# A WKV recurrence and a routed feed-forward layer on one core: another beginning and another order on SyncE and GpSimd

**Profiler page.** One profiled execution on the slowest core, in us unless ns is written; L12 is line 12 of the kernel. 1 busy time (PEld: TensorE's weight loads), 2 busy tenths in 40 slices (PEclk: granted clock), 3 DMA queues, 4 the chain that ended last, 5 costly groups with the idle time before them and its releaser, 6 DMA issues.

```text
span 1930.5 us, 39003 instructions
## 1 busy us (share of the span) xinstructions
PE 1828.7 (95%) x11226; PEld 1009.2 (52%) x11226; DVE 1755.7 (91%) x4152; ACT 1625.0 (84%) x3353; POOL 1554.3 (81%) x1417
## 2 busy tenths in 40 slices
PE   3199999999999999999999999999999999999999
PEld 2155555555555555555555555555555555555554
DVE  6899999999999999999989999989999999999982
ACT  5788888889888889889888888888988888988852
POOL 1688888878888888888878888878888888888870
PEclk9599999999999999999999999999999999999999
DMA  9377887787777788678778778778778878877742
GB/s 240 93 168 184 177 198 181 182 186 186 178 189 187 181 182 189 180 186 198 182 171 201 181 173 198 185 173 193 185 176 192 193 175 185 200 180 184 173 96 66
DMA packets 461351, 343.79 MB, mean 178 GB/s; under 512 B 295080, under 2 KB 427176, under 8 KB 461104
## 3 DMA queue, kind: packets, MB, share of 16 engines
q1 hardware_dynamic: 461104, 340.96, 74.2%
HBM read 139.50 MB, written 67.11 MB: 107 GB/s over the span
## 4 chain that ended last, share of the span: by engine, by line
PE 47%; SPq 18%; DVE 17%; DMA 10%; issue 6%; POOL 2%; ACT 1%; DVEq 0%; POOLq 0%
PE out_ps L601 11%; PE out_ps L602 11%; PE out_ps L603 11%; DMA x_parts<-x_half 9%; SPq L317 7%; SPq L308 6%; SPq L301 3%; PE yx_ps L577 3%; DVE v_t L712 3%; DVE q_ps L736 2%; DVE xb L753 2%; DVE den L746 2%; PE hl_ps L585 2%; DVE p_ps L736 2%; POOL ek L372 2%
## 5 line engine op out<-in xcount | busy, mean ns | idle before, releaser
L601 PE MATMUL out_ps<-w_hi,x_parts 128*128 128x512 f16 x2048 | 777.6, 380 | 0.0
L602 PE MATMUL out_ps<-w_lo,x_parts 128*128 128x512 f16 x2048 | 777.6, 380 | 0.0
L603 PE MATMUL out_ps<-w_hi,x_parts 128*128 128x512 f16 x2048 | 777.4, 380 | 0.0
L372 POOL TENSOR_TENSOR ek<-e_t,grow 128x512 f32<-128x512 f32 x256 | 326.6, 1276 | 215.1 <-DVE e_t L712 215.1
L736 DVE TENSOR_TENSOR_SCAN q_ps<-own_ps,ek 128x255 f32<-128x255 f32 x512 | 327.2, 682 | 73.5 <-POOL ek L372 67.8
L380 POOL TENSOR_TENSOR ekv<-ek,v_t 128x512 f32<-128x512 f32 x256 | 325.9, 1273 | 52.4 <-DVE v_t L712 33.3
L400 POOL TENSOR_TENSOR y_t<-num,den 128x510 f32<-128x510 f32 x256 | 325.3, 1271 | 31.8 <-ACT den L499 12.8
L603 PEld LDWEIGHTS out_ps<-w_hi,x_parts 128*128 128x128 f16 x2048 | 200.2, 98 | 242.2 <-issue 0.6
L601 PEld LDWEIGHTS out_ps<-w_hi,x_parts 128*128 128x128 f16 x2048 | 200.4, 98 | 191.8 <-issue 0.6
L602 PEld LDWEIGHTS out_ps<-w_lo,x_parts 128*128 128x128 f16 x2048 | 200.3, 98 | 186.4 <-issue 0.5
L406 POOL TENSOR_TENSOR x_half<-xn,x_half 128x1024 f16<-128x1024 f32 x128 | 273.4, 2136 | 18.2 <-ACT x_half L491 18.2
(11 more groups left out here) (120 smaller groups left out, 3372.4 us busy)
## 6 DMA issues: line engine op xcount, KB each, us to landing
xb<-in_x_dram SPq DMA_DIRECT2D x128, 512.0 KB, 5.0
ctx_sb<-in_ctx_dram SPq DMA_DIRECT2D x256, 256.0 KB, 6.8
e_quad<-e_nat SPq DMA_DIRECT2D x1024, 64.0 KB, 2.0
out_dram<-xb SPq DMA_DIRECT2D x128, 512.0 KB, 3.0
x_parts<-x_half SPq DMA_TRANSPOSE x256, 3.9
xb<-in_L_ffn_W_dram SPq DMA_DIRECT2D x1, 2048.0 KB, 9.5
xn<-in_L_ffn_W_dram SPq DMA_DIRECT2D x1, 1024.0 KB, 11.7
x_parts<-in_L_ffn_W_dram SPq DMA_DIRECT2D x1, 1024.0 KB, 13.7
```

Source lines behind the costliest of these rows:

```text
L372: nc.gpsimd.tensor_tensor(ek[:, i], e_t[:, i], grow[:, 2 * q:2 * q + 2, :], ALU.mult).then_inc(S["ek_ready"], 1)
L601: nc.tensor.matmul(out_ps[o][:, :], x_hi[:, j, k, :], w_hi[:, k, at], start=(k == 0), stop=False)
L602: nc.tensor.matmul(out_ps[o][:, :], x_hi[:, j, k, :], w_lo[:, k, at], start=False, stop=False)
L603: nc.tensor.matmul(out_ps[o][:, :], x_lo[:, j, k, :], w_hi[:, k, at], start=False, stop=False)
```

**Old kernel.**

| What | Value |
|---|---|
| median of 3 runs (lowest to highest) | 1937.36 us (1936.59 to 1939.32) |
| profiled execution, its own time | 1932.35 us |
| span of the profile | 1930.5 us |
| PE, DVE, ACT, POOL busy over the span | 95%, 91%, 84%, 81% |
| PE busy between 400 and 1000 us | 589.03 us of 600 |
| PE busy between 0 and 100 us | 23.5 us, at a granted clock of 0.50 to 1.00 |
| mean of POOL products of the quotient (L400), 256 of them | 1271 ns |
| DMA share of 16 engines, 400 to 1000 us | 0.77 |

**Computes.**

```python
def wkv_step(carry, kv):                       # along T = 256, for 64 sequences and 1024 channels
    p, q, o = carry                            # numerator, denominator, running maximum
    no = max(o, u + k); A = exp(o - no); E = exp(u + k - no)
    y = (A * p + E * v) / (A * q + E)
    no2 = max(w + o, k); A2 = exp(w + o - no2); E2 = exp(k - no2)
    return (A2 * p + E2 * v, A2 * q + E2, no2), y

x = x + scan(wkv_step, k=layernorm(x), v=ctx)  # x, ctx: (64, 256, 1024) f32
t = layernorm(x)
out = t @ W.T                                  # W: (1024, 1024)
probs = softmax(t @ gate_w.T)                  # 8 experts, the best 2 renormalised, times 16
lora = sum over experts of wmat * ((t @ A[e].T) @ B[e].T)   # rank 16
x = x + out + lora
```

**Patch.** At the beginning, all 21 weight groups move from the end of step -1 and the head of step 0 into the four quarters of step 0, behind each quarter's recurrence work (6, 6, 7 and 2 groups). They rotate over five PSUM banks instead of three. Every third low part (7 of 21) is computed by GpSimd from a copy in SBUF that ScalarE writes additionally. SyncE loads the second part of W and the small matrices ahead of the rest of W, and VectorE takes their maxima in that order. Half of the first `move_e` is issued by ScalarE. TensorE and SyncE wait for the split weights at step 1. In every step, SyncE issues the transposes of tile 1 ahead of the loads of x and ctx, and `move_e` ahead of the second load of x. GpSimd computes the low part of tile 0 (`rest_x`) ahead of the quotient in quarter 2, and that of tile 1 at the end of quarter 3 instead of behind the first quotient of the next step.

```diff
--- before.py
+++ after.py
         W_GROUPS = CH * 2
         SETUP = W_GROUPS + 2 + 1 + 2
-        set_banks = [out_ps[0], out_ps[1], hl_ps]
+        set_banks = [out_ps[0], out_ps[1], hl_ps, yx_ps[0], yx_ps[1]]
+        BANKS = len(set_banks)
+        by_pool = [n for n in range(SETUP) if n % 3 == 1]
+        by_vector = [n for n in range(SETUP) if n % 3 != 1]
+        low_stage = x_half[:, 1].rearrange("p m h -> p (m h)").bitcast(F32).rearrange("p (m n) -> p m n", m=2)
+
...
+        def wait_for_weights(eng):
+
+            eng.wait_ge(S["low_by_vector"], len(by_vector))
+            eng.wait_ge(S["low_by_pool"], len(by_pool))
...
@@ -257,15 +274,16 @@
             for o in range(2):
                 chunks = slice(HC * o, HC * o + HC)
                 group([b_stage[:, t].rearrange("p e r -> p (e r)") for t in range(CH)[chunks]], sc[:, 1:2],
-                      b_hi[:, :].rearrange("k (p t) -> k t p", t=CH)[:, chunks],
-                      b_lo[:, :].rearrange("k (p t) -> k t p", t=CH)[:, chunks])
+                      b_hi[:, :].rearrange("k (p t) -> k p t", t=CH)[:, :, chunks],
+                      b_lo[:, :].rearrange("k (p t) -> k p t", t=CH)[:, :, chunks])
             return groups
         def set_now(s, q):
             if s.loop is not None:
                 return range(0)
-            return {(-1, 3): range(0, 9), (0, 0): range(9, 15), (0, 1): range(15, SETUP)}.get((s.number, q), range(0))
+            return {(0, 0): range(0, 6), (0, 1): range(6, 12), (0, 2): range(12, 19),
+                    (0, 3): range(19, SETUP)}.get((s.number, q), range(0))
...
-                row += stage.shape[1]
+            first_row = [sum(stage.shape[1] for stage in w_stages[:n]) for n in range(len(w_stages))]
+
+            def load_w(n):
+                stage = w_stages[n]
+                sp.dma_start(stage, W_v[:, first_row[n]:first_row[n] + stage.shape[1]]).then_inc(w_loaded[n], 16)
+
+            load_w(1)
             sp.dma_start(a_stage, A.rearrange("e r h -> (e r) h")).then_inc(S["lora_loaded"], 16)
             sp.dma_start(gate_stage[0:NE], gate_w).then_inc(S["lora_loaded"], 16)
             sp.dma_start(b_rows[:, :, :],
                          B.rearrange("e (p t) r -> p e (t r)", t=CH)).then_inc(S["lora_loaded"], 16)
+            load_w(0)
+            load_w(2)
             def store(b, j):
...
-            def move_e(b):
+            def move_e(b, blocks=range(QUADS)):
                 wait(sp, S["exp_ready"], b.count(2, 2))
-                for a in range(QUADS):
+                for a in blocks:
                     for g in range(QUADS):
...
@@ -320,18 +343,18 @@
                 if s.ago(3).real:
                     store(s.ago(3), 1)
                 if s.loop is None and s.number == 1:
-                    sp.wait_ge(S["set_split"], SETUP)
+                    wait_for_weights(sp)
+                if s.ago(2).real:
+                    turn_x(s.ago(2), 1)
                 if s.ago(-2).real:
                     load_x(s.ago(-2), 0)
                 if s.ago(-1).real:
                     wait(sp, S["v_turned"], s.count(PAIRS, 0))
                     load_ctx(s.ago(-1))
-                if s.ago(2).real:
-                    turn_x(s.ago(2), 1)
+                if s.ago(-1).real:
+                    move_e(s.ago(-1))
                 if s.ago(-2).real:
                     load_x(s.ago(-2), 1)
-                if s.ago(-1).real:
-                    move_e(s.ago(-1))
                 if s.ago(1).real:
                     turn_x(s.ago(1), 0)
                 if s.ago(2).real:
@@ -339,8 +362,8 @@
             load_ctx(Batch(None, 0, NB))
+            move_e(Batch(None, 0, NB), range(2))
             load_x(Batch(None, 1, NB), 0)
-            move_e(Batch(None, 0, NB))
             load_x(Batch(None, 1, NB), 1)
...
@@ -355,12 +378,11 @@
             pool.wait_ge(S["ident_ready"], 1)
             nc.gpsimd.affine_select(out=ident[:, :], in_=ident[:, :], compare_op=ALU.not_equal, fill=1.0, base=0,
                                     pattern=[[-1, P]], channel_multiplier=1).then_inc(S["ident_ready"], 1)
-            pool.wait_ge(S["maxed"], 1 + len(w_stages) + 3)
-            nc.gpsimd.partition_all_reduce(largest_all[:, :], largest[:, :], P, MAX).then_inc(S["max_ready"], 1)
-
             pool.wait_ge(S["lora_loaded"], 16 * 3)
             nc.gpsimd.tensor_copy(b_stage[:, :, :, :].rearrange("p t e r -> p e t r"),
                                   b_rows[:, :, :].rearrange("p e (t r) -> p e t r", t=CH)).then_inc(S["b_sorted"], 1)
+            pool.wait_ge(S["maxed"], 1 + len(w_stages) + 3)
+            nc.gpsimd.partition_all_reduce(largest_all[:, :], largest[:, :], P, MAX).then_inc(S["max_ready"], 1)
             def keys(b, q):
...
+            def low_weights(s, q):
+
+                for n in set_now(s, q):
+                    if n in by_pool:
+                        _, _, _, hi, lo = set_parts()[n]
+                        pool.wait_ge(S["set_copied"], by_pool.index(n) + 1)
+                        pool.wait_ge(S["set_high"], n + 1)
+                        nc.gpsimd.tensor_tensor(lo, staged_view(n), hi, ALU.subtract).then_inc(S["low_by_pool"], 1)
+
             def rest_x(b, j):
                 wait(pool, S["half_ready"], b.count(2, j + 1))
...
@@ -407,16 +438,17 @@
             def step(s):
                 for q in range(PAIRS):
+                    if q == 2 and s.ago(1).real:
+                        rest_x(s.ago(1), 0)
                     last = (s, q - 1) if q else (s.ago(1), PAIRS - 1)
                     if last[0].real:
                         quotient(*last)
-                    if q == 0 and s.ago(2).real:
-                        rest_x(s.ago(2), 1)
-                    if q == 2 and s.ago(1).real:
-                        rest_x(s.ago(1), 0)
                     coming = (s, q + 1) if q < PAIRS - 1 else (s.ago(-1), 0)
                     if coming[0].real:
                         keys(*coming)
+                    low_weights(s, q)
+                    if q == 3 and s.ago(1).real:
+                        rest_x(s.ago(1), 1)
             steps(pool, step)
...
@@ -440,6 +472,10 @@
                     if n == 0:
                         act.wait_ge(S["scales"], 1)
                     act.wait_ge(S["set_turned"], n + 1)
+                    if n in by_pool:
+                        if by_pool.index(n) >= 2:
+                            act.wait_ge(S["low_by_pool"], by_pool.index(n) - 1)
+                        nc.scalar.activation(staged_view(n), src, ACT.Copy, scale=scl).then_inc(S["set_copied"], 1)
                     nc.scalar.activation(dst, src, ACT.Copy, scale=scl).then_inc(S["set_high"], 1)
...
@@ -469,6 +505,15 @@
                 ln_weights(S["ln1_step"], st, b, n + 2, 10)
                 nc.scalar.activation(dst, src, ACT.Exp, scale=st[:, 3:4],
                                      bias=st[:, 4:5]).then_inc(S["exp_ready"], 1)
+
+            def move_half_e(b):
+
+                act.wait_ge(S["exp_ready"], b.count(2, 2))
+                for a in range(2, QUADS):
+                    for g in range(QUADS):
+                        act.dma_start(e_quad[a * Q:a * Q + Q, b.slot(2)].rearrange("i (j g) c -> i j g c", j=J)[:, :, g],
+                                      e_nat[g * Q:g * Q + Q].rearrange("i j (a c) -> i j a c", a=QUADS)[:, :, a]
+                                      ).then_inc(e_moved[b.slot(2)], 16)
             def second_norm(b, j):
...
                 wait(act, S["xn_ready"], b.count(2, j + 1))
+                if b.loop is None and b.number == 0 and j == 1:
+                    act.wait_ge(S["low_by_pool"], len(by_pool))
                 wait(act, x_moved[j], b.ago(1).count(32, 32))
                 nc.scalar.activation(x_half[:, j, 0, :], xn[:, j, :], ACT.Copy).then_inc(S["half_ready"], 1)
...
@@ -517,7 +564,6 @@
                     j = q // 2
                     if s.loop is None and s.number == -1 and q == 3:
                         tables()
-                    high_weights(s, q)
                     if q % 2 and ffn.real:
                         wait(act, S["hwt_turned"], ffn.count(2, j + 1))
                         wait(act, S["out_summed"], ffn.count(4, 2 * j))
@@ -525,11 +571,14 @@
                     last = (s, q - 1) if q else (s.ago(1), PAIRS - 1)
                     if last[0].real:
                         reciprocal(*last)
+                    high_weights(s, q)
                     if ffn.real and q % 2 == 0:
                         weigh(ffn, j)
                     if q == 0 and s.ago(-1).real:
                         first_norm(s.ago(-1), 1)
+                        if s.loop is None and s.number == -1:
+                            move_half_e(s.ago(-1))
                     if q in (1, 2) and s.ago(1).real:
                         second_norm(s.ago(1), q - 1)
...
                         pe.wait_ge(S["lora_loaded"], 16 * 3)
-                    if n >= len(set_banks):
```

(48 more changed lines are left out.)

**Forecast.** TensorE was taken to set the pace from about 100 us on, and VectorE's batch 0 to hold up the start before that. Beginning 12 plus loop 8 made 20 us: 1937 to 1917 us, range 1900 to 1932.

**After the run.** Run time went up by 2.6%.

The changed kernel takes 1987.2 us (1985.19 to 1989.09) against 1936.97 us for the kernel before (1935.88 to 1939.32): a ratio of 1.0257, 95% interval 1.024 to 1.0275, so 50 us slower.

The account below looks back on a forecast made before the run.

Parts of the forecast that it names:

- 1.3 us for the low part of tile 0: Beginning: tile 0's low part no longer stands behind a GpSimd quotient, bringing the first product forward by 1.3 us.
- The stated way to the slower side: Loop: tile 0's transposes land 0.5 us later in 64 steps, costing 32 us, giving 1957 us; slower: chance 0.10.
- SyncE's order: Loop: tile 1's transposes ahead of the loads and earlier moves save 8 of TensorE's 14.5 us of x_parts waits.
- The beginning: Before the loop: recurrence first, fewer splits on VectorE and more banks bring the first product forward 10 to 13 us.
- putting the recurrence ahead of the splits: Beginning: VectorE, ready at 29.09 us, turns first keys at 37.46 behind nine weight groups; recurrence first returns up to 8 us.

**Why the prediction was wrong.**

The prediction was 1917 us (1900 to 1932), a gain of 20 us; measured were 1987.2 us, a loss of 50.

**The main cause, and the step that failed.** The change lets GpSimd compute the low part of tile 1 at the end of quarter 3, and that puts 2.14 us of work ahead of the last quotient of the batch in the recurrence, which in the kernel before came first. TensorE turns that quotient's y in the middle of quarter 0 of the next step. Before, the quotient ended 0.93 us ahead of the turn in the median; pushed back by 2.14 us, it ends behind it, and TensorE, which sets the pace, stalls in nearly every step: 59.8 us in 54 waits between 130 and 1850 us, 1.1 us each. Counted from the start of one matmul to the next the stall costs 1.27 us, which is what the two numbers leave (2.14 - 0.93 = 1.21, and 0.05 from the quotient's end to the turn). In the whole execution 57 stalls make 72 us; less the 6.65 us that the beginning gained and the 14.5 us of waits for the transposes that went away, this is close to the measured loss. The prediction looked at GpSimd's reordering only for what it brings forward (1.3 us for the low part of tile 0) and never asked what the other half pushes back: that cost stood in its sum at nothing. With tile 1's low part alone put back, the kernel took 1921.93 us instead of 1987.2; with it left where it is and TensorE turning that half of y two chunks later, 1910.73 us. These two runs from opposite sides show the cause. The second run had 72 us of stalls to win back by this count, and took 76 us less.

**The stated way to the slower side was another one.** It named tile 0's transposes, landing 0.5 us later behind a load of x in each step and so making the kernel 20 us slower. They did take longer, 5.28 us in the median from the first issue to the last landing of the pair instead of 4.49. But with SyncE's old order put back and the rest changed, the kernel still took 1987.16 us, and TensorE had no waits for the transposes in the loop of the changed kernel. SyncE's order is not what cost the time.

**The beginning.** Forecast was that the recurrence first, fewer splits on VectorE and more banks would bring the first product forward by 10 to 13 us, and GpSimd's early low part of tile 0 by 1.3; the sum took 12. Batch 1 did start 9.5 us earlier (67.74 instead of 77.24 us), but the first product came only 6.65 us earlier in the changed kernel (91.97 instead of 98.62); in the five other kernels with the new beginning it came 7.7 to 10.9 us earlier. The two largest of these six gains, 10.2 and 10.9 us, belong to the two kernels with SyncE's old order; with one profile each that is a hint, no more, that SyncE's new order holds up the first transposes. The return from putting the recurrence ahead of the splits was 4.9 us, not up to 8, as VectorE then waited 3.92 us for the moves of the keys. And a head start in front of the loop is not yet a gain at its end: with the new beginning alone the kernel was 3.8 us faster, while its profiled run had started its products 10.9 us earlier.

**SyncE's order.** Forecast was that the transposes of tile 1 ahead of the loads would save 8 us of the 14.5 us that TensorE waited for `x_parts`. With the new beginning and GpSimd's old order the kernel took 1934.19 us with SyncE's old order and 1925.06 us with its new one, and TensorE's waits for `x_parts` were 26.0 and 14.5 us; so this term was right in direction and near in size (9 us). SyncE's issues in one step of the changed kernel:

```profile
1044.51 4.83 SPq L340 DMA_TRANSPOSE x_parts<-x_half  x2
1049.45 0.53 SPq L320 DMA_DIRECT2D xb<-in_x_dram  x1
...
1053.28 10.92 SPq L331 DMA_DIRECT2D e_quad<-e_nat  x16
1064.31 0.52 SPq L320 DMA_DIRECT2D xb<-in_x_dram  x1
1064.94 3.21 SPq L340 DMA_TRANSPOSE x_parts<-x_half  x2
```

The transposes of tile 1 stand ahead of the loads now. Of the 4.83 us from their first issue to the end of their second, some 2 us are a wait for the low part; the issues themselves take 2.7 us in the median of the loop, and took 6.7 us behind the loads.

But the new order puts the transposes at the head of SyncE's queue, and they need the low part of tile 1 early. In the changed kernel with GpSimd's old order put back SyncE waited for it 198.4 us in all between 130 and 1850 us, and TensorE kept 14.5 us of waits for `x_parts`, all in front of tile 0. With the early low part and the later turn of y SyncE waited 112.6 us and TensorE not at all: the transposes landed 1.3 us (tile 0) and 6.2 us (tile 1) ahead of their projection in the median, against 0.52 and 0.65 us in the kernel before. So the reordering that did the harm seems also to be what lets SyncE's order pay in full: with TensorE asking for y 1.3 us later the changed kernel took 1910.73 us, 27 us less than the kernel before (1938.18 beside it). The later turn was not run in the kernel before, but TensorE had no wait for y there that it could have removed.

Without the misplaced low part the kernel came to 1921.93 us, 16 us less than before (1937.99 beside it), so without that step the sum of 20 us would have been near. That is partly luck, as one of its two parts was not: the beginning alone gave 3.8 us of the 12.

The Trainium skill (Perfetto Trace Analysis, section Identifying Performance Opportunities, Optimization Strategy) advises to look for gaps on the engine in question and for the instruction that releases each, and says that a bubble that repeats can mean that buffers are too few. The trace agrees with the advice: the repeated gap of 1.1 us had one releaser. It was no lack of buffers here, since the changed order of two operations on GpSimd made it and removed it.

**What to carry to other kernels.**

When an operation is moved ahead of another on an engine that runs in order, write down for both what waits for them and with how much slack; the one that is pushed back needs more slack than the moved one lasts (here 0.93 us against 2.14). A busy share of 81% on an engine says nothing about that: GpSimd was not what set the pace, and yet one swapped pair on it cost 65 us (1987.2 against 1921.93). Where the early result is wanted all the same, look at the consumer: work that TensorE has anyway, put in front of the late operand, covered the delay at no cost, though with only 0.09 us to spare.

**What the runs showed of the hardware.**

Every tenth step, at the end of the ten steps that the loop's body holds, is 2 to 3 us longer than the median (32.0, 31.6, 31.7 and 32.2 us against 29.44 in the changed kernel), and TensorE's wait there has no releaser in the profile (four waits put down to issue, up to 2.6 us). The four long steps stand at the same places in all seven kernels, 30.4 to 31.0 us against 28.14 in the fastest one. What causes them was not tested.

The same kind of pair of transposes by DMA occupies SyncE for different times, depending on what was issued before it. In medians of the loop it was 2.6 us behind the 16 moves (tile 0, kernel before), 3.2 us behind the moves and one load of 0.5 MB (tile 0, changed kernel) and 6.7 us right behind loads of 1.5 MB (tile 1, kernel before).
